# Routing token numbers instead of rows: a mixture-of-experts tail whose experts fetch their own rows and add into the output in DRAM

## The chip, the cores and the metric

The kernel is one program on one core of a Trainium2 chip. The metric is device time in microseconds (us), the median of several executions. One more execution is recorded by the hardware profiler; all rows of a profile below are from that one execution.

## The reference, cut to what matters

Two attentions come first and are not touched by the change. What stands behind them is a feed-forward layer of 8 experts over 4096 tokens (16 sequences of 256) of width 256. Each token goes to the two experts with the highest logits.

```python
h = _rmsnorm(x, ln2_w).reshape(-1, HID)              # 4096 x 256
logits = jnp.einsum('th,eh->te', h, gate_w)          # 8 experts
rprobs = jax.nn.softmax(logits.astype(jnp.float32), axis=-1)
topw, topi = jax.lax.top_k(rprobs, TOPK)             # TOPK = 2
topw = topw / jnp.sum(topw, axis=-1, keepdims=True)
...
for e in range(E):
    w1 = w13[e, :FFN]                                # FFN = 512
    w3 = w13[e, FFN:]
    g = jax.nn.silu(h @ w1.T) * (h @ w3.T)
    out = out + jnp.einsum('tf,hf->th', g, w2[e]) * wfull[:, e:e + 1]
return x + out.reshape(B, S, HID)
```

## The kernel before, in words

The program is written engine by engine, with semaphores between the engines. It runs in stages. Each stage is one block (in which every engine has its own list of instructions) and ends when all engines have finished it; then GpSimd (POOL) clears the stage's semaphores, and the next stage begins.

1. `build` fills constants. ScalarE's queue also writes zeros over the whole buffer `xs` in DRAM (72 tiles of 128 rows, one transfer of 9216 KB).
2. `project_and_attend` and `attend_again` are the two attentions. The second one stores, for each sequence, the residual `r` and the normalized rows `h2` to DRAM (`store`, lines 745 to 749).
3. A block of its own: ScalarE's queue issues 16 loads of all the experts' weights (lines 1729 and 1730) and waits for the zeros of `xs`.
4. `route`: VectorE (DVE) picks two experts for every token in a chain of some 50 small instructions and works out, for each of the 8192 pairs of a token and an expert, a slot in a list in which each expert's tokens stand together and begin at a multiple of 128. Slots are kept in `rows`, the two weights of a token in `weight`, each tile's expert in `expert`.
5. `dispatch`: SyncE (SP) loads `h2` 32 times, 128 rows at a time; POOL sends each tile's rows to their slots in `xs` by indirect DMAs, two for a tile (64 in all, line 1429).
6. `experts`: 72 tiles of 128 slots. SP loads tile j of `xs` (line 1476) and stores tile j of `ys` (line 1481). On TensorE (PE) step j is: transpose `g` of tile j - 1 (`turn_g`), the up products of tile j (`up`, 8 passes of 512 columns), transpose `x` of tile j + 1 (`turn_x`), the down product of tile j - 1 (`down`, 8 passes of 256 columns). `up` and `down` begin with a load of the expert's number into a register of PE's sequencer (`expert_of`, line 1572). ScalarE (ACT) copies the transposed tiles and applies the silu; DVE multiplies (line 1516) and copies `y` out of PSUM (line 1509). A loop holds two tiles a turn.
7. `combine`: for each of 32 tiles of tokens POOL gathers two tiles of `ys` (line 1649), SP loads `r`, DVE multiplies by the weights and adds (lines 1659 and 1664), SP stores `out`.

The order of work is the order in which it is written on each engine; nothing reorders it.

Of the kernel before, what the change touches and what calls it, by code (L numbers as in the profile page):

```python
# [30 lines left out]
TILES = 2 * NT + E  # L31
# [551 lines left out]
def attend_again(nc, dram, const):  # L583
# [45 lines left out]
    with ExitStack() as ctx:  # L629
# [78 lines left out]
        with nc.Block() as block:  # L708
            @block.sync
            def _(sp):  # L710
# [34 lines left out]
                def store(b):  # L745
                    sp.wait_ge(r_out, b + 1)
                    sp.dma_start(dram["r"][b].rearrange("(t p) d -> p t d", p=P), r_[b % 2][:]).then_inc(r_stored[b % 2], 16)
                    sp.wait_ge(h2_out, b + 1)
                    sp.dma_start(dram["h2"][b].rearrange("(t p) d -> p t d", p=P), h2[b % 2][:]).then_inc(h2_stored[b % 2], 16)
# [545 lines left out]
def route(nc, dram, const):  # L1295

    with ExitStack() as ctx:
# [28 lines left out]
        with nc.Block() as block:  # L1326
            @block.vector
            def _(dve):
# [61 lines left out]
                link(v.reciprocal(const["weight"][:, 0, :], den[:]))  # L1390
                link(tt(const["weight"][:, 1, :], ex[:], const["weight"][:, 0, :], ALU.mult))
# [16 lines left out]
def dispatch(nc, dram, const):  # L1408

    RING = 4  # L1410
    with ExitStack() as ctx:
        h = [ctx.enter_context(nc.sbuf_tensor(f"p7_h{k}", [P, D], F32)) for k in range(RING)]
        sems = Sems(nc, ctx, "p7")
        h_in, sent = (sems.some(n, RING) for n in ("h_in", "sent"))
        h2 = dram["h2"].rearrange("b (t p) d -> (b t) p d", p=P)
        with nc.Block() as block:
            @block.sync
            def _(sp):
                for t in range(NT):
                    if t >= RING:  # L1420
                        sp.wait_ge(sent[t % RING], 32 * (t // RING))
                    sp.dma_start(h[t % RING][:], h2[t]).then_inc(h_in[t % RING], 16)

            @block.gpsimd
            def _(pool):
                for t in range(NT):
                    pool.wait_ge(h_in[t % RING], 16 * (t // RING + 1))
                    for k in range(2):
                        nc.gpsimd.indirect_dma_start(  # L1429
                            dram["xs"], bass.IndirectOffsetOnAxis(ap=const["rows"][:, k, t:t + 1], axis=0), h[t % RING][:], None,  # L1430
                            bounds_check=TILES * P - 1).then_inc(sent[t % RING], 16)
                for k in range(RING):
                    pool.wait_ge(sent[k], 32 * (NT // RING))

        sems.clear()


def experts(nc, dram, const):

    LOOPS = (TILES - 2) // 2  # L1440
    with ExitStack() as ctx:
        def sb(name, shape, dt=F32):
            return ctx.enter_context(nc.sbuf_tensor(f"p8_{name}", shape, dt))
# [5 lines left out]
        x = [sb(f"x{s}", [P, D]) for s in range(2)]  # L1449
# [7 lines left out]
        (x_in, x_turned, xT_out, gate_done, up_done, silu_out, g_out, g_turned, gT_out, down_done, y_out, y_stored) = (  # L1457
            sems.two(n) for n in ("x_in", "x_turned", "xT_out", "gate_done", "up_done", "silu_out", "g_out", "g_turned", "gT_out",
                                  "down_done", "y_out", "y_stored"))

        xs = dram["xs"].rearrange("(j p) d -> j p d", p=P)
        ys = dram["ys"].rearrange("(j p) d -> j p d", p=P)

        def steps(eng, step):

            step(0, 0)
            with eng.Fori(0, LOOPS) as i:
                for u in (1, 2):
                    step(i, u)
            step(0, TILES - 1)  # L1470

        with nc.Block() as block:
            @block.sync
            def _(sp):
                def load(i, u):
                    sp.dma_start(x[u % 2][:], xs[2 * i + u]).then_inc(x_in[u % 2], 16)

                def store(i, u):
                    sp.wait_ge(y_out[u % 2], i + u // 2 + 1)
                    carry(sp, const)  # L1480
                    sp.dma_start(ys[2 * i + u], y[u % 2][:]).then_inc(y_stored[u % 2], 16)

                def step(i, u):
                    if u + 2 < TILES and not (u == 2 and False):
                        sp.wait_ge(x_turned[u % 2], i + u // 2 + 1)
                        carry(sp, const)
                        load(i, u + 2)
                    if u > 0:
                        store(i, u - 1)

                load(0, 0)
                load(0, 1)
                step(0, 0)
                with sp.Fori(0, LOOPS - 1) as i:
                    for u in (1, 2):
                        step(i, u)
                for u in (TILES - 3, TILES - 2, TILES - 1):
                    step(0, u)
                store(0, TILES - 1)
                for s in range(2):  # L1500
                    sp.wait_ge(y_stored[s], 16 * TILES // 2)

            @block.vector
            def _(dve):
                def out(i, u):
                    s, n = u % 2, i + u // 2
                    dve.wait_ge(down_done[s], n + 1)
                    dve.wait_ge(y_stored[s], 16 * n)
                    nc.vector.tensor_copy(y[s][:], py[s][:]).then_inc(y_out[s], 1)

                def step(i, u):
                    s, n = u % 2, i + u // 2
                    dve.wait_ge(up_done[s], n + 1)
                    dve.wait_ge(silu_out[s], n + 1)
                    dve.wait_ge(g_turned[s], n)
                    nc.vector.tensor_tensor(g[s][:], pu[:], sg[s][:], ALU.mult).then_inc(g_out[s], 1)  # L1516
                    if u > 0:
                        out(i, u - 1)

                steps(dve, step)  # L1520
                out(0, TILES - 1)

            @block.scalar
            def _(act):
                def gT_copy(i, u):
                    s, n = u % 2, i + u // 2
                    act.wait_ge(g_turned[s], n + 1)
                    act.wait_ge(down_done[s], n)
                    nc.scalar.copy(gT[s][:], pgT[:]).then_inc(gT_out[s], 1)  # L1529

                def xT_copy(i, u):
                    s, n = u % 2, i + u // 2
                    act.wait_ge(x_turned[s], n + 1)
                    act.wait_ge(up_done[s], n)
                    nc.scalar.copy(xT[s][:], px[:]).then_inc(xT_out[s], 1)  # L1535

                def step(i, u):
                    s, n = u % 2, i + u // 2
                    if u > 0:
                        gT_copy(i, u - 1)  # L1540
                    act.wait_ge(gate_done[s], n + 1)
                    act.wait_ge(g_out[s], n)
                    nc.scalar.activation(sg[s][:], pg[:], ACT.Silu).then_inc(silu_out[s], 1)
# [226 lines left out]
```

## Time and profile before

| | us |
|---|---|
| median of 3 runs | 1447.7 (1446.02 to 1453.16) |
| the profiled execution, its own time | 1458.43 |
| its span, first to last instruction | 1456.7 |
| `experts`, first transpose to last copy of `y` | 936.5 to 1362.7 |
| mean granted clock of TensorE | 0.872 |

Shares of the span in which engines are busy: PE 76%, DVE 46%, ACT 36%, POOL 29%. These are means over stages that have different limits, so they say little by themselves; the table's third line and the stages' borders say more. The granted clock is a share of 2.4 GHz.

### The profile page before, as it was taken

How to read it: one execution, taken by the hardware profiler on the slowest of the kernel's cores; microseconds unless marked ns; L12 is line 12 of the kernel's file. 1: busy time of each engine (PE TensorE's matmuls, PEld its weight loads, DVE VectorE, ACT ScalarE, POOL GpSimd, SP SyncE). 2: the span in 40 equal slices, each digit the busy share in tenths (PEclk: the TensorE clock that was granted, in tenths of full speed). 3: DMA queues.
4: the chain of work that ended last, by engine and by line, in shares of the span. 5: the costliest groups of instructions: out<-in, count | busy, mean ns of one | idle time of the engine just before them, and what ended most of it. 6: DMA issues, size and time to landing. Idle time of an engine off the chain costs nothing. (4 is left out here: it accounts for less than half of the span.)

```text
span 1456.7 us, 24312 instructions
## 1 busy us (share of the span) xinstructions
PE 1106.2 (76%) x7380; PEld 732.9 (50%) x7381; DVE 663.0 (46%) x2134; ACT 529.6 (36%) x1147; POOL 421.3 (29%) x735
## 2 busy tenths in 40 slices
PE   1799999997468899999996000299999999999300
PEld 1566666653345677776664000166666666666200
DVE  4688888870347788888732300011211121111233
ACT  0256666664113576666553000022222222222000
POOL 3211122100424567665443067300000000000376
PEclk9999999996578999999887555599999999999755
DMA  9998888740354566544502844211111111111366
GB/s 325 155 138 136 135 136 136 104 62 23 92 93 82 82 123 124 99 97 87 89 32 80 310 133 152 75 40 47 43 43 47 47 43 43 47 47 43 101 196 179
DMA packets 123391, 148.08 MB, mean 102 GB/s; under 512 B 16928, under 2 KB 98720, under 8 KB 123296
## 3 DMA queue, kind: packets, MB, share of 16 engines
q1 hardware_dynamic: 101520, 108.10, 37.5%
q10 hardware_dynamic: 15632, 22.02, 4.3%
q0 software_dynamic: 6144, 16.79, 3.6%
q8 instruction: 48, 0.79, 0.3%
q14 instruction: 47, 0.39, 0.1%
HBM read 57.72 MB, written 44.04 MB: 70 GB/s over the span
## 5 line engine op out<-in xcount | busy, mean ns | idle before, releaser
L1582 PE MATMUL psum<-experts_w,p_xT 128*128 x576 | 262.3, 599 | 0.9 <-ACT p_xT L1535 0.5
L1516 DVE TENSOR_TENSOR p_g<-psum,p_sg 128x512 f32<-128x512 f32 x72 | 49.8, 692 | 347.4 <-PE psum L1582 347.4
L1649 POOL DMA_INDIRECT p_y<-ys,rows x64 | 65.8, 1029 | 459.9 <-PEq L1626 440.7
L289 DVE TENSOR_REDUCE s_mx<-psum 128x2 f32<-128x512 f32 x256 | 163.3, 684 | 43.2 <-PE psum L448 42.5
L382 ACT ACTIVATE s_w<-psum 128x512 f32<-128x512 f32 x256 | 138.8, 596 | 64.8 <-PE psum L461 63.9
L1582 PEld LDWEIGHTS psum<-experts_w,p_xT 128*128 128x128 f32 x576 | 104.9, 192 | 106.5 <-issue 106.5
L1016 ACT ACTIVATE s_w<-psum 128x384 f32<-128x384 f32 x256 | 112.8, 489 | 71.3 <-PE psum L1135 70.1
L1592 PE MATMUL psum<-experts_w,p_gT 128*128 x576 | 136.3, 380 | 0.8 <-ACT p_gT L1529 0.8
L780 POOL TENSOR_SCALAR_AFFINE_SELECT s_w<-s_w 128x256 f32<-128x256 f32 x256 | 100.9, 410 | 118.6 <-ACT s_w L1016 117.2
L872 DVE CUSTOM_DVE_ANT_0 s_masked_scores<-psum,mask 128x256 f32<-128x256 f32 x256 | 107.0, 418 | 37.9 <-PE psum L1122 37.8
L1592 PEld LDWEIGHTS psum<-experts_w,p_gT 128*128 128x128 f32 x576 | 103.9, 190 | 12.6 <-issue 1.5
L1559 PE MATMUL psum<-ident,p_x 128*128 128x128 f32 x144 | 27.8, 275 | 106.8 <-DMA p_x<-xs 106.8
L1121 PE MATMUL psum<-s_ks,s_qs 48*128 48x256 f32 x256 | 85.5, 381 | 26.7 <-DMA s_ks<-s_kl 13.0
L1535 ACT COPY p_xT<-psum 128x256 f32<-128x256 f32 x72 | 27.0, 374 | 205.3 <-PE psum L1559 205.3
L1559 PEld LDWEIGHTS psum<-ident,p_x 128*128 128x128 f32 x144 | 20.5, 143 | 145.3 <-issue 145.3
L1529 ACT COPY p_gT<-psum 128x512 f32<-128x512 f32 x72 | 42.2, 586 | 129.5 <-PE psum L1568 129.5
L460 PE MATMUL psum<-s_qs,s_ks 50*128 50x256 f32 x256 | 83.3, 359 | 7.7 <-ACT s_w L382 7.4
L1134 PE MATMUL psum<-s_qs,s_ks 50*128 50x256 f32 x256 | 83.2, 374 | 3.2 <-ACT s_w L1016 3.2
L1429 POOL DMA_INDIRECT xs<-p_h,rows x64 | 62.5, 977 | 72.7 <-DMA p_h<-h 54.4
L447 PE MATMUL psum<-s_ks,s_qs 48*128 48x256 f32 x256 | 77.1, 334 | 6.7 <-DVE s_mx L289 3.6
L1211 PE MATMUL psum<-s_wo,s_aT 128*128 128x256 f32 x256 | 77.2, 454 | 5.9 <-ACT s_aT L1037 5.9
L1121 PEld LDWEIGHTS psum<-s_ks,s_qs 48*128 48x128 f32 x256 | 47.5, 193 | 64.5 <-DVE s_mx L874 28.8
(190 smaller groups left out, 2303.8 us busy)
## 6 DMA issues: line engine op xcount, KB each, us to landing
s_qs<-s_qh SPq DMA_DIRECT2D x128, 128.0 KB, 4.8
xs<-zero ACTq DMA_DIRECT2D x1, 9216.0 KB, 36.2
p_x<-xs SPq DMA_DIRECT2D x72, 128.0 KB, 2.0
ys<-p_y SPq DMA_DIRECT2D x72, 128.0 KB, 1.7
s_x<-in_x SPq DMA_DIRECT2D x32, 256.0 KB, 4.2
s_qs<-s_ql SPq DMA_DIRECT2D x64, 128.0 KB, 4.5
s_ks<-s_kh SPq DMA_DIRECT2D x64, 128.0 KB, 6.6
experts_w<-in_w ACTq DMA_DIRECT2D x8, 1024.0 KB, 14.1
```

Source lines behind the costliest of these rows:

```text
L289: nc.vector.tensor_reduce(mx[u % 2][:, :, col(h)], ps0[n % SCORES][:].rearrange("p (c k) -> p c k", k=S), AX.X, ALU.max).then_inc(score_us ...
L382: nc.scalar.activation(w[h // 4][:, h % 4, :], ps2[n % EXPS][:], ACT.Exp, scale=SCALE).then_inc(exp_done, 1)
L447: return nc.tensor.matmul(out[:, 0:S], qa[:, 0:P], ka, start=True, stop=True)
L460: return nc.tensor.matmul(out[:, 0:S], ka[:, 0:P], qa, start=True, stop=True)
L780: nc.gpsimd.affine_select(out=view, in_=view, compare_op=ALU.is_ge, fill=0.0, base=0, pattern=[[0, 2], [1, P]], channel_multiplier=-1).the ...
L872: nc.vector.tensor_tensor_reduce(masked_scores[n % SCORES][:, 0:S], ps0[n % SCORES][:, 0:S], const["mask2"][:], 1.0, -3.0e38, ALU.add, ALU ...
L1016: nc.scalar.activation(w[h // 4][:, h % 4, :], ps2[n % EXPS][:, 0:W2], ACT.Exp, scale=SCALE).then_inc(exp_done, 1)
L1121: return nc.tensor.matmul(out[:, 0:S], qa[:, P:S], ka, start=True, stop=True)
L1134: return nc.tensor.matmul(out[:, 0:S], ka[:, 0:P], qa, start=True, stop=True)
L1211: mm = nc.tensor.matmul(ps1[m % RING][:, t * D:(t + 1) * D], src[:, cc, t * P:(t + 1) * P], tile[:, cc, :], start=(cc == 0), stop=(cc == D ...
L1582: mm = nc.tensor.matmul(out[:], xT[s][:, c, :], w13[:, e, c, half * FF:(half + 1) * FF], start=(c == 0), stop=(c == DC - 1))
L1592: mm = nc.tensor.matmul(py[s][:], gT[s][:, f, :], w2[:, e, f, :], start=(f == 0), stop=(f == FC - 1))
```

## The change

- The buffer `xs` and its zeros go. A list `slots` of 71 x 128 entries takes its place: each entry holds a token's number and its weight. At the start it is filled with entries that name spare rows (4096 to 4223) and weight 0. `h2` and the new `acc` have 128 spare rows each, which are zeroed.
- `attend_again` stores the residual into `acc` where it stored it into `r`.
- The block with the weights' loads goes. Its loads stand at the head of `route`'s block, half on SP's queue and half on ACT's.
- `dispatch` scatters 8 bytes per token and choice instead of rows: 64 indirect DMAs with no loads before them.
- `experts` has 71 tiles, written out without a loop. SP loads 1 KB of `slots` for each tile (a ring of 4, `METAS`), POOL gathers `x` by these numbers (a ring of 3, `XS`), DVE's copy of `y` multiplies by the weights, and POOL adds `y` into `acc` with an accumulating indirect DMA. Each of these additions waits until the one before has landed.
- `combine` goes. At the end of `experts` SP copies `acc` to `out` in four DMAs from DRAM to DRAM, 1 MB each.

```diff
-TILES = 2 * NT + E
+TOKENS = NT * P
+TILES = 2 * NT + E - 1
...
-                    sp.dma_start(dram["r"][b].rearrange("(t p) d -> p t d", p=P), r_[b % 2][:]).then_inc(r_stored[b % 2], 16)
+                    sp.dma_start(dram["acc"][b * S:(b + 1) * S].rearrange("(t p) d -> p t d", p=P), r_[b % 2][:]).then_inc(r_stored[b % 2], 16)
...
@@ route
+            @block.sync
+            def _(sp):
+                for e in range(0, E // 2):
+                    sp.dma_start(const["w13"][:, e], dram["w13"][e].rearrange("(c p) o -> p c o", p=P)).then_inc(const["w_experts_in"], 16)
+                    sp.dma_start(const["w2"][:, e], dram["w2"][e].rearrange("(c p) o -> p c o", p=P)).then_inc(const["w_experts_in"], 16)
...
             @block.scalar
             def _(act):
+                for e in range(E // 2, E):
+                    act.dma_start(const["w13"][:, e], dram["w13"][e].rearrange("(c p) o -> p c o", p=P)).then_inc(const["w_experts_in"], 16)
+                    act.dma_start(const["w2"][:, e], dram["w2"][e].rearrange("(c p) o -> p c o", p=P)).then_inc(const["w_experts_in"], 16)
...
@@ dispatch
             @block.gpsimd
             def _(pool):
+                pool.wait_ge(const["padded"], 3 * 16)
                 for t in range(NT):
-                    pool.wait_ge(h_in[t % RING], 16 * (t // RING + 1))
                     for k in range(2):
                         nc.gpsimd.indirect_dma_start(
-                            dram["xs"], bass.IndirectOffsetOnAxis(ap=const["rows"][:, k, t:t + 1], axis=0), h[t % RING][:], None,
-                            bounds_check=TILES * P - 1).then_inc(sent[t % RING], 16)
+                            dram["slots"], bass.IndirectOffsetOnAxis(ap=const["rows"][:, k, t:t + 1], axis=0), const["meta"][:, t, k, :], None,
+                            bounds_check=TILES * P - 1).then_inc(sent, 16)
...
@@ experts
+            @block.sync
+            def _(sp):
+                for j in range(TILES):
+                    if j >= METAS:
+                        sp.wait_ge(y_added, 16 * (j - METAS + 1))
+                    sp.dma_start(meta[j % METAS][:], slots[j]).then_inc(meta_in[j % METAS], 16)
+                sp.wait_ge(y_added, 16 * TILES)
+                parts = 4
+                rows = TOKENS // parts
+                out = dram["out"].rearrange("b s d -> (b s) d")
+                for n in range(parts):
+                    sp.dma_start(out[n * rows:(n + 1) * rows], dram["acc"][n * rows:(n + 1) * rows]).then_inc(copied, 16)
+                sp.wait_ge(copied, 16 * parts)
+
+            @block.gpsimd
+            def _(pool):
+                def gather(j):
+                    pool.wait_ge(meta_in[j % METAS], 16 * (j // METAS + 1))
+                    if j >= XS:
+                        pool.wait_ge(x_turned, j - XS + 1)
+                    nc.gpsimd.indirect_dma_start(x[j % XS][:], None, dram["h2"], token(j), bounds_check=TOKENS + P - 1).then_inc(x_in[j % XS], 16)
+
+                gather(0)
+                gather(1)
+                for j in range(TILES):
+                    if j + 2 < TILES:
+                        gather(j + 2)
+                    pool.wait_ge(y_out, j + 1)
+                    if j:
+                        pool.wait_ge(y_added, 16 * j)
+                    nc.gpsimd.indirect_dma_start(dram["acc"], token(j), y[j % 2][:], None, bounds_check=TOKENS + P - 1,
+                                                 compute_op=ALU.add).then_inc(y_added, 16)
...
+                def out(j):
+                    dve.wait_ge(down_done, j + 1)
+                    if j >= 2:
+                        dve.wait_ge(y_added, 16 * (j - 1))
+                    nc.vector.tensor_scalar(y[j % 2][:], py[j % 2][:], meta[j % METAS][:, 1:2], None, ALU.mult).then_inc(y_out, 1)
...
@@ build
+                act.wait_ge(filled, 19)
+                act.dma_start(dram["slots"].rearrange("(j p) c -> j (p c)", p=P),
+                              const["pads"][0:TILES].rearrange("j p c -> j (p c)")).then_inc(const["padded"], 16)
+                for n in ("h2", "acc"):
+                    act.dma_start(dram[n][TOKENS:TOKENS + P], const["zero"][:]).then_inc(const["padded"], 16)
```

Two places show what the prediction rests on. In the program before, POOL has nothing in `experts`, and SP's queue moves both tiles; these are SP's rows for the first tiles there (`p8_x0` and `p8_x1` are the two buffers of `x`, `p8_y0` and `p8_y1` those of `y`, and the semaphore that a row waits for stands in brackets):

```order
L1476 DMA p8_x0<-xs 128x256
L1476 DMA p8_x1<-xs 128x256
L1476 DMA p8_x0<-xs 128x256 [waits p8_x_turned0]
...
L1476 DMA p8_x1<-xs 128x256
L1481 ISA [waits p8_y_out0]
L1481 DMA ys<-p8_y0 128x256
```

Now POOL's list has both, one behind the other (`p8_meta0` to `p8_meta3` hold the numbers and weights of four tiles):

```order
L1488 DMA p8_x0<-h2,p8_meta0 128x256 [waits p8_meta_in0]
L1488 DMA p8_x1<-h2,p8_meta1 128x256 [waits p8_meta_in1]
L1488 DMA p8_x2<-h2,p8_meta2 128x256 [waits p8_meta_in2]
L1498 DMA acc<-p8_y0,p8_meta0 4224x256 [waits p8_y_out]
L1488 DMA p8_x0<-h2,p8_meta3 128x256 [waits p8_x_turned,p8_meta_in3]
L1498 DMA acc<-p8_y1,p8_meta1 4224x256 [waits p8_y_added,p8_y_out]
L1488 DMA p8_x1<-h2,p8_meta0 128x256 [waits p8_x_turned,p8_meta_in0]
L1498 DMA acc<-p8_y0,p8_meta2 4224x256 [waits p8_y_added,p8_y_out]
```

The load of `x` for tile 3 had only to wait for a free buffer; the gather of `x` for tile 3 stands behind the addition of tile 0, the gather of tile 4 behind the addition of tile 1, and so on.

On PE the order of a step is as it was. These are its rows from one transpose of `x` to the down product behind it, now (TENSOR_LOAD is the load of the expert's number):

```order
L1553 MATMUL psum<-ident,p_x 128x128 [waits p8_xT_out,p8_x_in2]
L1553 MATMUL psum<-ident,p_x 128x128
L1565 TENSOR_LOAD expert
L1565 ISA x2
L1584 ISA [waits p8_y_out,p8_gT_out]
L1584 MATMUL psum<-experts_w,p_gT 128x256
```

Before, the same rows stand at lines 1559, 1572 and 1592. The down product of tile j stands behind the transpose of tile j + 2, and behind a load into a register.

## Rows read from the trace of the kernel before

**Rows 1.** The page: the span, and PE's busy tenths in 40 slices of it.

```profile
span 1456.7 us, 24312 instructions
...
PE   1799999997468899999996000299999999999300
```

**Rows 2.** Windows: stretch, us, busy of PE, PEld, DVE, ACT, POOL, clock, DMA share, GB/s.

```profile
50.00:60.00 10.00, 7.29 (x43) 5.15 (x42) 6.77 (x14) 2.01 (x4) 3.33 (x4) 1.00 1.09 158
...
796.00:820.00 24.00, 0.00 (x0) 0.00 (x0) 0.00 (x0) 0.00 (x0) 0.00 (x0) 0.50 0.99 360
...
840.70:925.00 84.30, 0.00 (x0) 0.00 (x0) 0.00 (x0) 0.00 (x0) 62.03 (x64) 0.50 0.44 148
...
952.00:1352.00 400.00, 400.00 (x1512) 247.13 (x1511) 76.81 (x138) 107.37 (x207) 0.00 (x0) 1.00 0.14 45
```

**Rows 3.** Timeline of one tile in the experts' stage: start, us, engine, line, operation, idle before.

```profile
955.55 0.38 PE L1559 MATMUL psum<-ident,p_x 128*128 128x128 f32 x2
...
955.77 1.89 PE L1592 MATMUL psum<-experts_w,p_gT 128*128 x8
...
957.70 0.42 DVE L1509 COPY p_y<-psum 128x256 f32<-128x256 f32 x1 [1.26 <-PE psum L1592]
...
961.37 0.38 PE L1559 MATMUL psum<-ident,p_x 128*128 128x128 f32 x2
```

**Rows 4.** Timeline of the combine stage: POOL's gathers and DVE.

```profile
1370.90 0.49 DVE L1664 SCALAR_TENSOR_TENSOR p_t<-p_y,weight,p_t 128x256 f32<-128x256 f32 x1
...
1371.49 1.01 POOL L1649 DMA_INDIRECT p_y<-ys,rows  x1 [0.30 <-DVE p_t L1664]
...
1372.81 1.01 POOL L1649 DMA_INDIRECT p_y<-ys,rows  x1 [0.30 <-issue]
...
1375.65 0.48 DVE L1659 SCALAR_TENSOR_TENSOR p_t<-p_y,weight,p_r 128x256 f32<-128x256 f32 x1 [1.66 <-DMA p_y<-ys,rows]
```

**Rows 5.** The line of `expert_of`: its register loads, by engine; durations in ns.

```profile
L1572 PEldq TENSOR_LOAD <-expert x14: 298/302/489, 936.5 to 979.9; - x14
```

**Rows 6.** Timeline of PE at the second tile of the experts' stage.

```profile
937.68 6.74 PE L1582 MATMUL psum<-experts_w,p_xT 128*128 x8 [0.55 <-ACT p_xT L1535]
...
945.20 0.66 PE L1568 MATMUL psum<-ident,p_g 128*128 128x128 f32 x4 [0.57 <-DVE p_g L1516]
...
946.20 3.70 PE L1582 MATMUL psum<-experts_w,p_xT 128*128 x8 [0.34 <-issue]
```

**Rows 7.** Timeline from the second attention's end to the dispatch.

```profile
796.02 0.39 ACTq L1729 DMA_DIRECT2D experts_w<-in_w  x1
...
820.10 0.09 DVE L1350 MEMSET p_ones_t<- 128x32 f32 x1 [24.95 <-PEq L1725]
...
840.72 38.14 SPq L1422 DMA_DIRECT2D p_h<-h  x17
...
843.77 1.27 POOL L1429 DMA_INDIRECT xs<-p_h,rows  x1 [53.47 <-DMA p_h<-h]
```

**Rows 8.** The dispatch's scatters: their durations in ns, and DMA to landing.

```profile
L1429 POOL DMA_INDIRECT xs<-p_h,rows x64: 969/973/1271, 843.8 to 924.5; - x64
...
DMA to landing us min/median/max: 2.4/2.4/2.7
```

**Rows 9.** DMA issues of the page: engine, count, KB each, median us to landing.

```profile
xs<-zero ACTq DMA_DIRECT2D x1, 9216.0 KB, 36.2
p_x<-xs SPq DMA_DIRECT2D x72, 128.0 KB, 2.0
```

**Rows 10.** Timeline of the first attention's start, and one load of the second's.

```profile
15.81 1.23 SPq L243 DMA_DIRECT2D s_bv<-in_bv  x1
...
23.32 1.41 POOL L267 COPY s_wq<-s_raw 128x128 f32<-128x128 f32 x4 [13.86 <-DMA s_bv<-in_bv]
...
365.82 0.46 SPq L753 DMA_DIRECT2D s_wo<-in_wo  x1
```

**Rows 11.** Timeline at the experts' end: the last copy of `y`.

```profile
1362.24 0.42 DVE L1509 COPY p_y<-psum 128x256 f32<-128x256 f32 x1 [2.76 <-PE psum L1592]
```

More of the change, by code:

```diff
@@ L1456, in experts, with token @@
         py = [banks.take([P, D]) for s in range(2)]
[L1457 to L1470, printed above, removed]
+        meta_in, x_in = sems.some("meta_in", METAS), sems.some("x_in", XS)
+        (x_turned, xT_out, gate_done, up_done, silu_out, g_out, g_turned, gT_out, down_done, y_out, y_added, copied) = (
+            sems.one(n) for n in ("x_turned", "xT_out", "gate_done", "up_done", "silu_out", "g_out", "g_turned", "gT_out",
+                                  "down_done", "y_out", "y_added", "copied"))
+        slots = dram["slots"].rearrange("(j p) c -> j p c", p=P)
+        def token(j):
+            return bass.IndirectOffsetOnAxis(ap=meta[j % METAS][:, 0:1].bitcast(U32), axis=0)
         with nc.Block() as block:
@@ L1474, in _ @@
             def _(sp):
[L1475 to L1489, printed above, removed]
@@ L1520, in _ @@
-                steps(dve, step)
-                out(0, TILES - 1)
+                def out(j):
[3 more added lines that the diff above has]
+                    nc.vector.tensor_scalar(y[j % 2][:], py[j % 2][:], meta[j % METAS][:, 1:2], None, ALU.mult).then_inc(y_out, 1)
+                for j in range(TILES):
+                    s = j % 2
+                    dve.wait_ge(up_done, j + 1)
+                    dve.wait_ge(silu_out, j + 1)
+                    if j >= 2:
+                        dve.wait_ge(g_turned, j - 1)
+                    nc.vector.tensor_tensor(g[s][:], pu[:], sg[s][:], ALU.mult).then_inc(g_out, 1)
+                    if j:
+                        out(j - 1)
@@ L1523, in _ @@
+                out(TILES - 1)
             @block.scalar
             def _(act):
[L1525 to L1535, printed above, removed]
@@ new lines, in xT_copy @@
+                def xT_copy(j):
+                    act.wait_ge(x_turned, j + 1)
+                    if j >= 2:
+                        act.wait_ge(up_done, j - 1)
+                    nc.scalar.copy(xT[j % 2][:], px[:]).then_inc(xT_out, 1)
+                xT_copy(0)
+                for j in range(TILES):
+                    if j:
+                        gT_copy(j - 1)
+                    act.wait_ge(gate_done, j + 1)
+                    if j >= 2:
+                        act.wait_ge(g_out, j - 1)
+                    nc.scalar.activation(sg[j % 2][:], pg[:], ACT.Silu).then_inc(silu_out, 1)
+                    if j < TILES - 1:
+                        xT_copy(j + 1)
@@ L1668, in build @@
+                turn_x(0)
+                for j in range(TILES):
+                    if j:
+                        turn_g(j - 1)
+                    up(j)
+                    if j < TILES - 1:
+                        turn_x(j + 1)
+                    if j:
+                        down(j - 1)
+                turn_g(TILES - 1)
+                down(TILES - 1)
+        sems.clear()
 def build(nc, dram):
```

219 lines of the change are left out of this document (56 added, 163 removed).

## The prediction

> **What bounds the kernel now.** I read the page first, for the stages: PE is full in two long stretches, and in between and at the end stand holes in which it does nothing [rows 1]. The windows then give each stage's limit. In `experts` PE is busy for all of 400 us at full clock [rows 2]: it alone sets the pace there, and the timeline gives it, 5.82 us a tile (961.37 - 955.55, the same place of two steps) [rows 3]. The holes are limited by something else: from 796 to 820 by the weights' transfers (DMA share 0.99, no engine busy), and in the dispatch by POOL, one indirect DMA after another while PE waits [rows 2]. Behind the last copy of `y`, at 1362.66, the combine takes what is left of the span, 94.0 us [rows 1, 11].
>
> So the change takes work out of holes, where each microsecond counts in full, and puts work into `experts`, where it costs nothing as long as PE stays the limit. The question is whether it does.
>
> **The change, part by part.** Terms are made against the profiled execution (1458.4 us, 10.7 above the median of the runs shown) and then applied to the median.
>
> *Start.* The 9216 KB of zeros take 36.2 us [rows 9], beside the first loads: SP's issue of a load takes 1.23 us there, and 0.46 at the start of the second attention; POOL's first work on the weights waits until 23.32 for `bv`, issued at 15.81 [rows 10]. Nine issues stand before `bv`; at 0.77 us less each it would come 6.9 us earlier, and its landing (7.5 us) can shorten by some 2. New fills and three small issues of ACT stand ahead of the first load: about 2 us. Net -6.5; ends 0 (another wait takes over) and -10.
>
> *Weights.* `route` begins at 820.10 and could begin when the weights' issue now begins, 796.02 [rows 7]: -24.1. The transfers go on beside `route` and half of the dispatch; nobody needs them before `experts`. Were `route` held by the issues, -15.
>
> *Dispatch.* POOL starts 3.05 us after SP's first load (843.77 - 840.72), and now has no load to wait for: -3.0 [rows 7]. The 64 scatters stay: 80.7 us from first to last, 1.28 apart [rows 8]. With 8 bytes for 1 KB they cost POOL the same if its time goes by descriptors, which are as many. On the DMA engines 12288 rows of 1 KB took 0.44 of 16 engines for 84.3 us, 48 ns a row [rows 2]; 8 rows per engine and DMA are 0.39 us, a third of the spacing. An 8-byte write would have to be over three times dearer than a row to matter.
>
> *Entry to experts.* A load of numbers comes first, then the gather where the load was: plus one indirect DMA, 2.84 us from issue to use (1372.81 to 1375.65) [rows 4]: +2.8.
>
> *One tile fewer.* -5.8.
>
> *The new ring in experts.* In POOL's list the gather of tile j + 2 stands behind the addition of tile j - 1, which waits for DVE's copy of `y`. So there is a ring over one tile: copy of `y` done, POOL starts the addition (0.10 later, 1371.49 against 1371.39), POOL starts the gather (1.32 later), `x` is there (2.84) [rows 4], PE transposes it, loads the expert's number, runs `down`, DVE copies `y`. From the start of `down` to the copy's end are 2.35 us (955.77 to 958.12) [rows 3]. From transpose to `down` it is 0.22 today, but only since the sequencer runs ahead while `up` executes. If PE waits at the transpose, the register's load (0.30 [rows 5]) and the address arithmetic are exposed. The one exposed case is the second tile, where from the first transpose of `g` to the next `up` 1.00 us pass, with PE idle for 0.34 "issue" [rows 6]; that has four transposes and this two, so I take 0.85, with ends 0.22 and 1.0. The ring: 0.10 + 1.32 + 2.84 + 0.85 + 2.35 = 7.46 us. PE's own path allows 5.82, and today `x` would be wanted 3.25 us behind the copy (961.37 - 958.12) where it now comes after 4.26. So PE waits in every tile from tile 3 to 70: 68 x (7.46 - 5.82) = +111.5. Bounds of the ring: with a landing of 2.4, the scatters' [rows 8], and 0.22, it is 6.39 (+39); with the longer 1.0 it is 7.61 (+122).
>
> *The accumulation.* No row shows an accumulating DMA. Its landing L matters twice. The next addition waits for it, a ring of L + 0.1. And SP loads the numbers of tile j + 2 only when tile j - 2 has landed, a ring over two tiles: 0.1 + L + 0.1 + 2.0 (a load of SP [rows 9]) + 0.1 + 2.84 + 0.85 + 2.35 = L + 8.34. It ties with 2 x 7.46 at L = 6.6. The nearest row, a plain scatter, has 2.4 [rows 8]; below that is nothing to gain, above 6.6 each microsecond costs a half, then a whole one per tile. I take 3.0.
> The Trainium skill (Collectives: The Full Stack, on reduce-scatter) says that an add in a DMA reads two sources for one write. That alone would double the 0.39 us of reading and leave L near 3.
>
> *The end.* 94.0 us of combine go. In their place: the last addition (0.1 + 3.0), SP's issue (0.4), 4.19 MB from DRAM to DRAM, the landing (2.0) and the block's end (0.5). The copy's rate is in no row; 360 GB/s [rows 2] gives 11.6 us if each byte counts once, 23.3 if its read and its write share that rate. I take 18, since a read and a write do meet in DRAM but the queue moves the byte once. Together 24: -70.0.
> The Trainium skill (DMA: Bandwidth & Descriptors, Latency and other measured facts) gives 207 to 214 GB/s per direction for copies between HBM tensors, which is 20 us; the sum would be 2 us higher.
>
> Sum: -6.5 - 24.1 - 3.0 + 2.8 - 5.8 + 111.5 - 70.0 = +4.9. The median goes from 1447.7 to 1452.6: I say 1452, no change that can be told from none (0.5% is 7 us, about what this measurement can tell).
>
> **Rivals.**
> - *The ring is short (faster).* If the gather lands in 2.4, or the register's load stays hidden, or both, the ring is 7.02, 6.83 or 6.39, and the sum -25, -38 or -68: 1423, 1410 or 1380. For it: the DMA queues are almost empty in `experts` (share 0.14 [rows 2]), where the combine's gathers came in pairs. Against: POOL's part of the gather, 1.0 us, is fixed, and the row with the exposed register load [rows 6]. It decides from a ring below 7.25 on.
> - *The accumulation is slow (slower).* If L is 8, the ring over two tiles gives 8.17 a tile, +48 more: 1500; at 10 the additions' own chain gives 10.1 and 1632. Against it stands the small data, 8 KB per engine; for it, that each row must be read in DRAM before it is written. It decides from L = 7 on.
> - *The clock drops (slower).* PE would be busy 5.8 of 7.46 us, 78%. At half clock a tile's up product takes 6.74 instead of 3.6 to 3.7 us [rows 6]. Were half of the tiles cold, a tile would take some 9.2 us on average: about 1570. Against it: at 50 to 60 us PE was busy for 73% with pauses and kept full clock [rows 2].
> - *8-byte scatters bind the dispatch (slower).* At 2.0 us each instead of 1.28 they cost 46 us: 1498.
> The Trainium skill (DMA: Bandwidth & Descriptors, Specifications) says that below 512 bytes a DMA engine reads, modifies and writes. That speaks for a dearer descriptor, not by itself for one over three times dearer.
>
> **How the numbers follow.** Forecast (ring 7.25 to 7.75): 0.48. Short ring 0.19, slow accumulation 0.16, clock 0.07, scatters 0.04; 0.06 is left for start and end being off by more than their ends. Likeliest: 1452, with 1435 to 1469 its own range. The forecast case straddles the start: 0.12 of it is faster by over 0.5%, 0.22 within, 0.14 slower. With the short ring and 0.03 of the rest, faster is 0.34; same 0.22; slower 0.44 with the three slow rivals. The range, 1398 to 1505, leaves out the shortest rings, the cold clock and L above 8.
>
> **What the new profile would show.** The step from transpose to transpose of `x` in `experts`: 7.46, with PE's wait before it put down to the gather, about 1.0 us; the gather starting 1.3 behind the addition; `down` 0.85 behind the transpose. `route` starting 24 us earlier relative to the second attention's end; scatters 1.28 apart; the last four DMAs landing some 20 us after their issue. I am wrong if the additions land later than 6.6 us, if the gathers wait for numbers and not for POOL, or if PE's clock leaves 1.0.

## The result: 1648 us, 13.5% slower, against a forecast of no change

| | before | after |
|---|---|---|
| median of four runs, us | 1450.43 (1446.02 to 1454.41) | 1647.96 (1640.67 to 1649.23) |
| span of the profiled execution, us | 1456.7 | 1645.5 |
| mean granted clock | 0.872 | 0.851 |

The ratio of the times is 1.135, with an interval of [1.130, 1.140]: slower by 197.5 us. The predicted range ended at 1505, so the prediction was wrong. The page of the changed kernel shows where the time went; the lines answer to [rows 1].

```profile
span 1645.5 us, 23162 instructions
...
PE   3899999846789999997000777777777777777773
...
PEclk9999999977799999987555888888888888888887
```

The holes in front of `experts` are narrower and the one at the end is gone, but PE, which was at 9 tenths through `experts`, is at 7, with a granted clock of 8 tenths. Windows over the whole of `experts` and over the copy at the end, with the columns of [rows 2]:

```profile
910.00:1625.00 715.00, 543.31 (x1555) 316.36 (x1553) 83.46 (x142) 109.60 (x211) 182.25 (x138) 0.84 0.17 26
1630.00:1645.50 15.50, 0.00 (x0) 0.00 (x0) 0.00 (x0) 0.00 (x0) 0.00 (x0) 0.50 0.82 271
```

Now one tile. These are rows of the timeline of the changed kernel (start, us, engine, line, operation, idle before); they answer to [rows 3] and [rows 4].

```profile
1102.55 0.48 DVE L1507 TENSOR_SCALAR p_y<-psum,p_meta 128x256 f32<-128x256 f32 x1 [5.62 <-PE psum L1584]
...
1103.84 1.57 POOL L1498 DMA_INDIRECT acc<-p_y,p_meta  x1 [7.24 <-DVE p_y L1507]
...
1105.72 1.06 POOL L1488 DMA_INDIRECT p_x<-h,p_meta  x1 [0.30 <-issue]
...
1108.58 0.62 PE L1553 MATMUL psum<-ident,p_x 128*128 128x128 f32 x2 [2.19 <-DMA p_x<-h,p_meta]
...
1109.58 3.22 PE L1584 MATMUL psum<-experts_w,p_gT 128*128 x8 [0.38 <-issue]
...
1112.84 0.48 DVE L1507 TENSOR_SCALAR p_y<-psum,p_meta 128x256 f32<-128x256 f32 x1 [5.73 <-PE psum L1584]
```

Read it as a ring: DVE's copy of `y` ends at 1103.03, POOL starts the addition, then the gather, `x` lands and PE transposes it, `down` runs, and DVE's next copy ends at 1113.32. This tile takes 10.29 us instead of the 7.46 that I forecast, and PE does nothing for 2.19 us in it. The timeline has 68 such steps from copy to copy (918.98 to 1614.44), and their mean is 10.23. The medians of the five terms, from the copy's end on, are 0.81, 1.88, 2.87, 0.85 and 3.82, so the tile shown is a common one except for its 1.00 between transpose and `down`, a length that no tile exceeds. The windows of the same tile give the granted clock (the column before the last two) in the up product, in the pause, in the transpose and in `down`:

```profile
1102.60:1106.40 3.80, 3.78 (x12) 1.52 (x9) 0.43 (x1) 1.19 (x2) 2.25 (x2) 1.00 0.16 11
1106.40:1108.60 2.20, 0.03 (x1) 0.03 (x1) 0.69 (x1) 0.00 (x0) 0.38 (x1) 1.00 0.50 103
1108.60:1109.60 1.00, 0.62 (x3) 0.23 (x3) 0.00 (x0) 0.37 (x1) 0.00 (x0) 0.55 0.07 1
1109.60:1112.80 3.20, 3.20 (x10) 2.62 (x11) 0.00 (x0) 0.01 (x1) 0.00 (x0) 0.61 0.03 5
```

Behind the pause PE is granted mostly the lower of its two levels (1.2 GHz of 2.4), and `down` takes 3.22 us where it took 1.89 [rows 3]. It is back at 1.00 for the next up product, and falls again behind the next pause. So it goes in nearly all tiles: in 4 of the 68 `down` kept the full clock (2.5 us from its start to the copy's end), behind pauses of 1.24, 1.46, 1.47 and 2.25 us.

The views of the additions' and of the gathers' line give all 71 of each (durations in ns), what POOL waited for ahead of them, who waited for their landing, and the landing; the first answers to [rows 8].

```profile
L1498 POOL DMA_INDIRECT acc<-p_y,p_meta x71: 1543/1574/1622, 920.3 to 1625.9; - x71
...
  DVE p_y L1507: 498.5, 68
...
  POOL acc L1498: 3.0, 1
...
DMA to landing us min/median/max: 3.7/3.8/3.9
```
```profile
L1488 POOL DMA_INDIRECT p_x<-h,p_meta x71: 1012/1061/1072, 900.8 to 1607.4; - x71
...
  issue: 21.3, 70
```

The additions waited for DVE's copy in 68 tiles: the ring that the prediction named is the one that holds. Only the last addition waited for the landing of the one before. The gathers waited for no buffer and, after the first, for no numbers: 70 of them stand 0.30 us behind POOL's instruction before, so it is POOL's order that holds them. From the first addition to the last, 70 steps, are 705.6 us, 10.08 a tile on average; this takes in the first and last tiles, which do not go around the ring. The same row gives the average tile of each experiment below.

In front of `experts` the changed kernel's timeline has these rows; they answer to [rows 7] and [rows 10].

```profile
11.13 0.59 SPq L244 DMA_DIRECT2D s_bv<-in_bv  x1
...
21.79 1.09 PE L527 MATMUL psum<-ident,s_xn 128*128 128x128 f32 x4 [21.79 <-POOL s_xn L279]
...
782.41 0.17 DVE L968 COPY logits<-psum 128x16 f32<-128x16 f32 x1 [3.76 <-PE psum L1244]
...
783.53 0.09 DVE L1351 MEMSET p_ones_t<- 128x32 f32 x1 [0.95 <-PEq L60]
...
805.06 1.27 POOL L1430 DMA_INDIRECT slots<-meta,rows  x1 [27.33 <-PEq L1424]
...
885.74 0.97 POOL L1430 DMA_INDIRECT slots<-meta,rows  x1 [0.30 <-issue]
896.86 3.13 SPq L1473 DMA_DIRECT2D p_meta<-slots  x4
900.84 1.06 POOL L1488 DMA_INDIRECT p_x<-h,p_meta  x1 [14.13 <-DMA p_meta<-slots]
...
903.83 0.66 PE L1553 MATMUL psum<-ident,p_x 128*128 128x128 f32 x2 [110.78 <-DMA p_x<-h,p_meta]
```

And the same for the end (the last copy of `y`, the last addition, the four copies to `out`), which answers to [rows 11]:

```profile
1623.23 0.48 DVE L1507 TENSOR_SCALAR p_y<-psum,p_meta 128x256 f32<-128x256 f32 x1 [2.71 <-PE psum L1584]
1625.94 1.54 POOL L1498 DMA_INDIRECT acc<-p_y,p_meta  x1 [3.05 <-DMA acc<-p_y,p_meta]
1629.67 2.50 SPq L1479 DMA_DIRECT2D out<-acc  x4
```

From these rows the whole difference of the two spans, 188.8 us, can be laid out beside the forecast. Before, the last copy of the logits started at 794.97.

| stretch | before | after | change | forecast |
|---|---|---|---|---|
| to the last copy of the logits | 794.97 | 782.41 | -12.6 | -6.5 |
| to the first instruction of `route` | 25.13 | 1.12 | -24.0 | -24.1 |
| to the first scatter | 23.67 | 21.53 | -2.1 | -3.0 |
| from the first to the last scatter | 80.7 | 80.7 | 0.0 | 0 |
| to the first transpose of `x` | 12.0 | 18.1 | +6.1 | +2.8 |
| to the end of the last copy of `y` | 426.2 | 719.9 | +293.7 | +105.7 |
| to the end | 94.0 | 21.8 | -72.2 | -70.0 |

Six of seven stretches are within 6.1 us of the forecast. `experts` is off by 188, which is (10.23 - 7.46) x 68.

### The profile page after: what moved, and what is told of

It reads as the page before. It is cut to its first block and busy times, and to the rows that moved or that the text cites. A ratio compares the mean times of both kernels' runs of the same rounds, so it can differ in the third digit from the quotient of the medians.

```text
span 1645.5 us, 23162 instructions
## 1 busy us (share of the span) xinstructions
PE 1225.6 (74%) x7358; PEld 789.9 (48%) x7358; DVE 635.4 (39%) x2068; ACT 527.8 (32%) x1144; POOL 543.0 (33%) x817
## 5 line engine op out<-in xcount | busy, mean ns | idle before, releaser
L1498 POOL DMA_INDIRECT acc<-p_y,p_meta x71 | 111.7, 1573 | 518.4 <-DVE p_y L1507 498.5
L1584 PE MATMUL psum<-experts_w,p_gT 128*128 x568 | 225.9, 566 | 18.8 <-issue 18.1
L1553 PE MATMUL psum<-ident,p_x 128*128 128x128 f32 x142 | 42.2, 395 | 260.9 <-DMA p_x<-h,p_meta 260.9
L1584 PEld LDWEIGHTS psum<-experts_w,p_gT 128*128 128x128 f32 x568 | 162.5, 301 | 78.2 <-issue 44.2
L1507 DVE TENSOR_SCALAR p_y<-psum,p_meta 128x256 f32<-128x256 f32 x71 | 34.3, 484 | 387.2 <-PE psum L1584 387.2
L1553 PEld LDWEIGHTS psum<-ident,p_x 128*128 128x128 f32 x142 | 16.8, 162 | 319.0 <-DMA p_x<-h,p_meta 206.4
L1488 POOL DMA_INDIRECT p_x<-h,p_meta x71 | 75.2, 1059 | 35.5 <-issue 21.3
```

Of the source, the lines that this page charges most:

```text
L1498: nc.gpsimd.indirect_dma_start(dram["acc"], token(j), y[j % 2][:], None, bounds_check=TOKENS + P - 1, compute_op=ALU.add).then_inc(y_added ...
L1553: mm = nc.tensor.transpose(px[:, c, :], x[j % XS][:, c * P:(c + 1) * P], const["ident"][:])
L1584: mm = nc.tensor.matmul(py[j % 2][:], gT[j % 2][:, f, :], w2[:, e, f, :], start=(f == 0), stop=(f == FC - 1))
```

## The experiments

Theory 1 after the result: the ring is as predicted, POOL's order closes it, and two kinds of size were wrong. POOL's own steps (0.81 from copy to addition, 1.88 for the addition) and the registers add about 1.4 us to the tile shown; the clock behind the pause adds about 1.4. The rivals: the accumulation's landing (3.8) or its memory traffic is what the tile waits for; or the 0.81 is the price of the additions' double wait; or the lower clock is a consequence that costs little. Unless said otherwise, each kernel is the changed one with the edit shown, and ratios are to the kernel before, timed beside it on the same chip (1452.29 for experiments 1 to 4, 1454.76 for 5 to 8).

### 1. The gather one tile further ahead (e1_ahead)

```diff
-    METAS, XS = 4, 3
+    METAS, XS = 6, 4
...
                 gather(1)
+                gather(2)
                 for j in range(TILES):
-                    if j + 2 < TILES:
-                        gather(j + 2)
+                    if j + 3 < TILES:
+                        gather(j + 3)
```

> The only change is how far ahead POOL gathers: the gather of tile j + 3 (not j + 2) stands ahead of the addition of tile j, with 4 buffers of x and 6 of numbers. Ring theory: today one ring of 10.27 us per tile runs through POOL's order (copy of y, addition, gather, transpose, down product); with one more tile of lead it spans two tiles, so it allows 5.2 us a tile, PE's own 5.82 us becomes the pace again, the granted clock in the experts' stage goes to 1.0, and 68 x 4.45 = 303 us go: about 1345 us. Rival, the stage is slow because its instructions on PE or the accumulating DMAs themselves are slow (straight code, contention): a tile stays above 9 us and the time above 1550.

Measured: 1353.19 us (1345.45 to 1359.83), ratio 0.930 [0.924, 0.936]. The same work is done; only the gather's place in POOL's order is another, with buffers for it. The timeline of one tile, and a window over 320 us of `experts`:

```profile
1103.53 0.38 PE L1554 MATMUL psum<-ident,p_x 128*128 128x128 f32 x2
...
1105.68 0.48 DVE L1508 TENSOR_SCALAR p_y<-psum,p_meta 128x256 f32<-128x256 f32 x1 [1.26 <-PE psum L1585]
...
1106.97 1.57 POOL L1499 DMA_INDIRECT acc<-p_y,p_meta  x1 [2.88 <-DVE p_y L1508]
...
1109.35 0.38 PE L1554 MATMUL psum<-ident,p_x 128*128 128x128 f32 x2
```
```profile
930.00:1250.00 320.00, 320.00 (x1211) 198.12 (x1210) 64.67 (x110) 85.47 (x165) 144.80 (x110) 1.00 0.30 46
```

5.82 us a tile, PE without a gap, clock 1.00. POOL is as slow as before (0.81 behind the copy, 1.57 long), and the DMAs do the same work in less time; neither matters any more. So the order costs 295 us (1647.96 - 1353.19), and the accumulation bounds nothing at this pace. The added buffers by themselves could not have done it, since the gathers of the changed kernel waited for no buffer. The prediction's terms without the ring, -106.6 in sum, would give 1345.7 from this batch's 1452.3; measured is 7.5 above.

### 2. PE kept busy in the pause (e2_warm)

Two products of 512 columns into a bank that nobody reads, ahead of each transpose of `x`. Nothing of the result changes.

```diff
                     if j < TILES - 1:
+                        if j:
+                            keep_busy()
                         turn_x(j + 1)
```

> The ring is kept; PE gets two more products of 512 columns into an unused bank just ahead of each transpose of x (left unread), in the time in which it now idles for 2.2 us. Clock theory: transpose (0.62 us) and down product (3.2 us) are slow because PE paused ahead of them and the granted clock fell to half; filled, they take 0.38 and 1.9, a tile takes 8.7 instead of 10.27 us, and the time is about 1540. Rival, they are slow because PE's sequencer has no lead there (register load, address arithmetic): the products change nothing or cost, 1645 to 1660, with the down product still above 3 us.

Measured: 1570.01 us, ratio 1.080 [1.074, 1.084]. One tile, and the window:

```profile
1107.18 1.88 PE L1591 MATMUL psum<-experts_w,ident 128*128 128x512 f32 x4
...
1109.63 0.44 PE L1553 MATMUL psum<-ident,p_x 128*128 128x128 f32 x2 [0.57 <-DMA p_x<-h,p_meta]
...
1110.57 1.99 PE L1584 MATMUL psum<-experts_w,p_gT 128*128 x8 [0.50 <-issue]
...
1112.60 0.48 DVE L1507 TENSOR_SCALAR p_y<-psum,p_meta 128x256 f32<-128x256 f32 x1 [4.53 <-PE psum L1584]
```
```profile
930.00:1250.00 320.00, 286.71 (x933) 154.53 (x933) 41.63 (x71) 55.97 (x108) 94.10 (x72) 1.00 0.19 30
```

More work on PE, and 78 us less time: the clock stays at 1.00 and `down` takes 1.99. The copy of `y` ahead of this one started at 1103.51, so this tile takes 9.09 (8.88 on average, (1547.7 - 925.9) / 70; the mean of the 68 steps in the ring is 8.99). Of the excess the clock has 10.23 - 8.99 = 1.24 us a tile, 84 us over 68 tiles. The ring without the clock's loss is 8.99 and not the 8.7 expected; `down` to the copy's end takes 2.51 where the kernel before had 2.35.

### 3. A plain scatter in place of the accumulation (e3_plain)

```diff
-                    nc.gpsimd.indirect_dma_start(dram["acc"], token(j), y[j % 2][:], None, bounds_check=TOKENS + P - 1,
-                                                 compute_op=ALU.add).then_inc(y_added, 16)
+                    nc.gpsimd.indirect_dma_start(dram["acc"], token(j), y[j % 2][:], None, bounds_check=TOKENS + P - 1).then_inc(y_added, 16)
```

> POOL's addition of y becomes a plain scatter of the same rows (rows are overwritten, not added, so the residual and the other expert's part are left out). Ring theory: the scatter keeps POOL 0.97 instead of 1.57 us, its landing falls from 3.8 to about 2.4, but only the first is in the ring: 0.6 us a tile, 41 us in all, about 1607. Rival, the accumulation's landing is in the ring (next addition or the numbers' load waits for it): 1.4 us or more a tile, about 1550.

The rows are overwritten and not added, so this kernel leaves out the residual and the other expert's part.

Measured: 1602.15 us, ratio 1.100 [1.094, 1.106]. Two consecutive tiles at POOL:

```profile
1101.70 1.03 POOL L1498 DMA_INDIRECT acc<-p_y,p_meta  x1 [6.35 <-DVE p_y L1506]
...
1103.04 1.04 POOL L1488 DMA_INDIRECT p_x<-h,p_meta  x1 [0.31 <-issue]
...
1111.47 1.03 POOL L1498 DMA_INDIRECT acc<-p_y,p_meta  x1 [7.39 <-DVE p_y L1506]
```

The gather follows 1.34 behind the scatter, where it followed 1.88 behind the addition. This tile takes 9.77, the average one 9.38 ((1581.8 - 925.5) / 70): 0.70 less than in the changed kernel, and the median is 46 us lower. The landing fell too, from 3.8 to a median of 2.5, by 1.3. Had the tile waited for issue and landing, 1.84 a tile or 125 us would be gone. The issue's 0.54 explains most of the gain; the rest is the clock's, since `down` kept the full clock in 16 of 68 tiles instead of 4 and is 0.20 shorter on average. The landing is not in the ring.

### 4. The expert's number loaded ahead of the pause (e4_regs)

```diff
                     up(j)
+                    e = expert_of(j - 1) if j else None
                     if j < TILES - 1:
                         turn_x(j + 1)
                     if j:
-                        down(j - 1)
+                        down(j - 1, e)
```

> The expert's number for the down product is loaded ahead of the transpose of x instead of behind it. Ring theory: from the transpose's start to the down product are now 1.00 us, of which 0.62 is the transpose itself at half clock; the load (0.30) and its check lie bare for some 0.35. The ring becomes 9.9 us, 25 us in all, about 1622. Rival, the load is hidden under the transposes anyway: no change, 1648.

Measured: 1584.38 us, ratio 1.089 [1.084, 1.094]. PE's rows of one tile:

```profile
1106.99 0.44 PE L1553 MATMUL psum<-ident,p_x 128*128 128x128 f32 x2 [2.05 <-DMA p_x<-h,p_meta]
1107.27 3.04 PE L1583 MATMUL psum<-experts_w,p_gT 128*128 x8
```

Transpose to `down` is 0.28, where the tile shown of the changed kernel had 1.00 and its 68 tiles a mean of 0.87; here the mean is 0.29. That is 0.58 a tile, 39 us. From `down` to the copy's end the mean falls as well, from 3.76 to 3.39: `down` kept the full clock in 20 of 68 tiles instead of 4, another 0.37 a tile, 25 us. The two make the 64 us measured, and the average tile agrees (9.18, (1562.8 - 920.0) / 70, against 10.08). I had expected 25 us in all. The register load that was hidden in the kernel before is a full term of the ring, and a shorter ring also gave some of the clock back.

### 5. The additions' order kept by DVE (e5_onewait)

```diff
                     pool.wait_ge(y_out, j + 1)
-                    if j:
-                        pool.wait_ge(y_added, 16 * j)
...
-                    if j >= 2:
-                        dve.wait_ge(y_added, 16 * (j - 1))
+                    if j:
+                        dve.wait_ge(y_added, 16 * j)
```

> The changed kernel, with the wait for the addition before moved from POOL to DVE's copy of y, so that POOL waits for one semaphore ahead of an addition, not two. In the changed kernel the addition starts 0.81 us behind the copy of y. Theory 1, this is POOL's own time from a released wait to the start of an indirect DMA (the 0.10 of the combine was only POOL's spacing): nothing changes, 1648 us. Theory 2, it comes from the second wait, behind which a register move stands: it falls to about 0.1, 0.7 us a tile, 48 us in all, 1600.

Measured: 1646.36 us, ratio 1.130 [1.126, 1.133], as the changed kernel. The copy and the addition behind it:

```profile
1104.72 0.48 DVE L1505 TENSOR_SCALAR p_y<-psum,p_meta 128x256 f32<-128x256 f32 x1 [5.93 <-PE psum L1582]
...
1106.01 1.57 POOL L1496 DMA_INDIRECT acc<-p_y,p_meta  x1 [7.55 <-DVE p_y L1505]
```

1106.01 - 1105.20 is 0.81 again, with one wait in place of two. The double wait is not its cause. Where the time goes, a row of the changed kernel shows, from the view of the additions' line in the window from 1100 to 1120:

```profile
L1498 POOLq MOVE  x2: 29/29/29, 1103.1 to 1113.4; - x2
```

The copies end at 1103.03 and 1113.32, and POOL's sequencer does this move, which belongs to the addition, within 0.1 us of each. The other 0.7 pass on POOL between the move and the start of the indirect DMA. What it does in them is not shown.

### 6. The 9216 KB of zeros written again (e6_fill)

The changed kernel with the old fill, into a buffer that nobody reads:

```diff
+                act.dma_start(dram["unused"].rearrange("(j p) d -> p j d", p=P),
+                              const["zero"][:].rearrange("p (j d) -> p j d", j=1).to_broadcast([P, 72, D])).then_inc(const["padded"], 16)
```

> The changed kernel, with the 9216 KB of zeros written at the start again, into an unused buffer. The start's term alone: the prediction took 6.5 us for it, the traces show TensorE's first work 8.0 us earlier and the second attention's end about 12.5. So 1654 by the first, 1660 by the last. Rival, the zeros were hidden: 1648.

Measured: 1656.45 us (1655.05 to 1664.3), 8.5 above the changed kernel's median, which comes from other runs; the spreads are 9 us in both and the ratios' intervals overlap (1.139 [1.1345, 1.1435] against 1.135 [1.130, 1.140]), so the times do not separate the term from nothing. The traces do: PE's first instruction moves from 21.79 to 32.67, and the last copy of the logits starts at 795.17, where it starts between 782.41 and 789.42 in the seven traces without the zeros that are otherwise the same up to there. The start's term, -6.5, had the right cause and nearly the right size.

### 7. The kernel before, with only its weights' loads moved (e7_weights)

```diff
-                for e in range(E):
-                    act.dma_start(const["w13"][:, e], ...
-                    act.dma_start(const["w2"][:, e], ...
-                act.wait_ge(xs_zeroed, 16)
...
+            @block.sync
+                for e in range(0, E // 2):
...
+            @block.scalar
+                for e in range(E // 2, E):
```

> The kernel before, with one part of the change: the weights' loads stand at the head of the routing block, on two queues. The prediction's term: 24.1 us less than the kernel before, ratio 0.983. Rival, the transfers slow the routing or the first scatters as much as they leave: less than 15 us.

Measured: 1442.08 us over nine runs, ratio 0.9915 [0.989, 0.994]: -12.4 us, not -24.1. The timeline:

```profile
792.72 0.17 DVE L967 COPY logits<-psum 128x16 f32<-128x16 f32 x1 [3.76 <-PE psum L1243]
...
793.84 0.09 DVE L1350 MEMSET p_ones_t<- 128x32 f32 x1 [0.95 <-PEq L59]
...
814.48 6.02 SPq L1432 DMA_DIRECT2D p_h<-h  x4
...
831.43 1.27 POOL L1439 DMA_INDIRECT xs<-p_h,rows  x1 [43.40 <-DMA p_h<-h]
```

`route` starts 1.12 behind the logits, as forecast. But the first load of `h2`, issued at 814.48, finds the DMA engines full. The window of the wait, and the landing of all DMAs on `h2` (the 32 loads and, before them, its 16 stores):

```profile
814.50:831.40 16.90, 0.00 (x0) 0.00 (x0) 0.00 (x0) 0.00 (x0) 0.00 (x0) 0.50 0.95 342
```
```profile
DMA to landing us min/median/max: 1.9/2.1/16.0
```

Until 831 the DMA share is 0.95: the weights are still on their way, a load of 128 KB takes up to 16.0 us to land instead of 2.1, and POOL waits for it. From the last logits to the first scatter are 38.7 us here, 48.8 in the kernel before and 22.7 in the changed one. Whether the load waits behind the weights on SP's own queue or shares the DMA engines with both queues' weights, this run does not separate. The move is worth its 24 us only where the dispatch loads nothing, which is another part of the same change. To price the two parts one by one misses that.

### 8. The first one, with the dispatch in the same block (e8_merged)

`dispatch` goes as a stage; its 64 scatters stand at the head of POOL's list in `experts`, and SP waits for them ahead of its first load.

```diff
             @block.sync
             def _(sp):
+                sp.wait_ge(sent, 2 * 16 * NT)
                 for j in range(TILES):
```

> The version with the gather three tiles ahead, with the scatter of numbers moved into the experts' block: SP's first load of numbers waits for the scatters' landing instead of for the end of a block. In the changed kernel 11.1 us pass from the start of the last scatter to SP's first load, 5.3 of them in POOL's drain at the block's end. Theory: about 5 landing and 1 of issue stay, so 6 to 7 us less than the version without the merge (ratio to the kernel before 0.930): ratio 0.925, 1346. Rival, the drain only moves: no change.

Measured: 1339.75 us (1339.15 to 1344.25), ratio 0.920 [0.917, 0.923], 13 below experiment 1. Timeline from the last scatter to the first transpose:

```profile
892.03 0.97 POOL L1489 DMA_INDIRECT slots<-meta,rows  x1 [0.30 <-issue]
896.53 2.71 SPq L1475 DMA_DIRECT2D p_meta<-slots  x6
...
902.12 0.66 PE L1563 MATMUL psum<-ident,p_x 128*128 128x128 f32 x2 [102.76 <-DMA p_x<-h,p_meta]
```

10.1 us, where experiment 1 takes 17.3 (892.59 to 909.87). These 7.2 us are the trace's; the rest of the 13 is within the spread of the runs of experiment 1. It is the fastest of all, 8% below the kernel before.

## Why the prediction was wrong, step by step

- **What bounds `experts`: right.** The new ring exists, PE waits for the gather in every tile from the third on, and the gather stands behind the addition at POOL.
- **The ring's sizes: wrong, and this is the failed step.** The prediction summed 0.10 + 1.32 + 2.84 + 0.85 + 2.35 = 7.46. Measured in the tile shown are 0.81 + 1.88 + 2.86 + 1.00 + 3.74 = 10.29; the mean of the 68 steps is 10.23, and 2.77 a tile over 68 tiles are the 188 us by which `experts` missed.
  - *Copy to addition, 0.10 taken, 0.81 measured.* I read it off [rows 4], where the gather starts 0.10 behind DVE's instruction. But that row says `[0.30 <-DVE ...]`: POOL was idle for 0.30 us there, the same as between two DMAs without any wait. It was never asleep, so the row does not show what a release costs. Experiment 5 shows that the 0.81 is not the second wait; some 0.7 of it pass on POOL itself, behind the release.
  - *The addition, 1.32 taken for its step, 1.88 measured.* The issue of an accumulating DMA takes POOL 1.57 us, where a plain one takes 1.03. Experiment 3 gives the difference in the step as 0.54. The prediction bounded the landing of the unknown operation and forgot to bound its issue.
  - *Gather to transpose, 2.84: right (median 2.87).*
  - *Transpose to `down`, 0.85: right.* The median of the 68 tiles is 0.85, their mean 0.87; the 1.00 of the tile shown is the longest. Experiment 4 shows that it is the register's load that stands there.
  - *`down` to the copy's end, 2.35 taken, 3.74 measured in the tile shown, 3.82 in the median:* at full clock it is 2.51 (experiment 2), so 0.16 are this step's own, and the rest is the clock, below.
- **The clock: a rival with 0.07, and the largest single term of the miss.** The rival had the right trigger (PE idle in each tile) but the wrong picture, "half of the tiles cold": here nearly every tile has its up product at 1.00 and its transpose and `down` near 0.6. Its counter-argument, the stretch from 50 to 60 us [rows 2], was weak: it is 10 us long, and a pause of some 2 us happens in it once, not in each tile. Also, the prediction held the rival apart from the forecast, but the forecast itself makes the pause. The prediction even named a clock that leaves 1.0 as a sign of being wrong. Of the 188 us the steps at full clock are (8.99 - 7.46) x 68 = 104, and the clock is the other 84. Experiment 2 shows it by adding work to PE and losing 78 us. The Trainium skill (TensorE: Matmul & The Clock Gate, HAM oscillation — how this bites in real kernels) tells of a kernel in which TensorE waits for a DMA in every tile and starts each one at the lower clock; this trace agrees, with a clock of 0.61 for `down` behind the wait of the tile shown and a slow `down` in 64 of 68 tiles, and here too the cure was the order of the work (experiment 1).
- **The accumulation's landing: 3.0 taken, 3.8 measured, not in the ring.** At 3.8 it binds nothing but the last addition, and experiment 3 confirms it; where it would begin to bind (6.6 in the prediction) no run measured. The rival of a slow accumulation, which decides from 7 us on, did not come.
- **Weights, -24.1: measured -24.0, with a condition that I did not state.** It holds because the loads of `h2` are gone (experiment 7).
- **Start, -6.5: measured -12.6 at the last logits, -8.0 at PE's first instruction.** The place of the last logits moves by some us from kernel to kernel with the same code ahead of it: 782.41 here is the earliest of seven, the others lie between 784.90 and 789.42. So a part of the 12.6 is chance; by the other six the term is 5.6 to 10.1.
- **Dispatch, -3.0: measured -2.1.** The scatters of 8 bytes stand 1.28 apart as the rows of 1 KB did; the rival that they bind is out.
- **Entry, +2.8: measured +6.1.** From the start of the last scatter to SP's first load pass 11.1 us in the changed kernel, where the kernel before had 8.8 (924.51 to 933.33); experiment 8 shows that the border of the stages is most of it. From that load to the first transpose are 6.97 us instead of 3.14, +3.8 where the forecast had +2.8. The 2.3 of the border had no term.
- **The end, -70.0: measured -72.2.** Two errors cancel in part. From the copy of `y` to SP's issue are 6.0 us instead of 3.5, since the last addition waits 3.05 for the one before it to land. From the issue to the span's end are 15.8 instead of 20.5. The 271 GB/s of the window above are a mean that takes in 3.5 us at the end in which nothing moves; a window from 1630 to 1642 has all 4.19 MB, at 350 GB/s. So the copy takes some 12 us, nearer to my lower bound of 11.6 than to the 18 taken. The Trainium skill (DMA: Bandwidth & Descriptors, Latency and other measured facts) has 207 to 214 GB/s per direction for copies between HBM tensors, measured on tiles of 128 rows of 16 KiB with a long pitch between rows; that would be 20 us for the 4.19 MB alone. The copy here, of contiguous pieces of 1 MB, is faster, and the measurement decides.
- **The chances.** Slower had 0.44, but the range ended 143 us short. Three terms on the ring that I did not have a direct row for (POOL's release, an issue not seen before, the clock behind a pause) went up, and in a ring they add. A range that took their upper ends together, and the clock, would have reached it.

## What to carry to other kernels

When an in-order queue holds both a wait for a tile's last step and the fetch of a later tile, write down the ring and see how many tiles ahead the fetch stands: one tile more cost one buffer of `x` and two of numbers here and was worth 295 us. Price each step of a ring by a row in which the engine was really asleep and the operation is the same, and add the clock as a term of the ring as soon as TensorE pauses in each turn. Two parts of a change can pay for each other, as the early weights and the missing loads did; a part alone may be worth half.

## What was not expected of the hardware

- POOL starts an indirect DMA 0.81 us after the copy that it waits for has ended (the median of 68 tiles; in two it took 1.75 and 2.14); without a wait its DMAs stand 0.30 apart.
- An accumulating indirect DMA of 128 rows of 1 KB takes POOL 1.57 us to issue and 3.8 to land; the plain one takes 1.03 and 2.5 (experiment 3). A scatter of 128 times 8 bytes takes 0.97, as one of 1 KB rows does [rows 8].
- After a pause of 2.2 us in a tile of 10.3 the granted clock was 0.55 to 0.61 for the next 4 us and then 1.00 again; `down` is slow in this way in 64 of 68 tiles.
- A load of 128 KB that is issued while 12.6 MB of weights are under way lands after up to 16.0 us instead of 2.1 (experiment 7).
- The additions, which by my estimate read and write 18.6 MB in DRAM (71 x 128 rows of 1 KB, both ways) in `experts`, slow nothing there: in experiment 1 PE is busy for 320 of 320 us beside them.
